# Two stages of a graph kernel, attention sums and distances, put into one block

## The chip, the cores and the metric

The kernel runs on one core of a Trainium2 chip. The metric is the device time of one execution in microseconds (us), lower is better. A core has TensorE (PE in the rows; PEld is its weight load), VectorE (DVE), ScalarE (ACT), GpSimd (POOL) and SyncE (SP), each with an instruction stream of its own that goes on in order; they wait for each other only through semaphores. DMAs are issued here by SP (plain copies) and by POOL (gathers and scatters with an index for each row).

## The reference

A graph network of two layers runs over 100,000 nodes of 64 features and 25,000 edges that are sorted by target node. The inputs of interest:

```python
edge_index = jnp.stack([src, dst])
x = _layernorm(x + _L0_gnn_ref(x, edge_index, edge_attr_16, ...), axis=-1)
x = _layernorm(x + _L1_gnn_ref(src, dst, x, edge_attr_3, ...), axis=-1)
```

Layer 0 is attention with 4 heads and a loop edge at each node: softmax over the edges of a target, the weighted sum of the source rows, a projection, ELU, and a layer norm. Layer 1 first makes a "distance" vector d for each edge from three numbers of it, and this needs nothing of layer 0:

```python
x = hood_coords / RADIUS
d = jax.nn.gelu(layer_norm(x @ Wd1 + bd1, g1, b1), approximate=False)
d = jax.nn.gelu(layer_norm(d @ Wd2 + bd2, g2, b2), approximate=False)
logits = w1[target] - w2[source] + d          # w1, w2, w3: features @ W1, W2, W3
e = jnp.exp(logits - seg_max[target])
a = e / denom[target]
out = jax.ops.segment_sum(a * (w3[source] + d), target, num_segments=m)
```

## The kernel before

The kernel is a row of stages. Each stage is a `Block`: inside it every engine has its own program, and at its end all five engines drain and meet at a barrier before any goes on. The stages are named by the prefix of their buffers:

- parameters, then `dense` (all nodes, and the edges' source and target rows gathered into the tile XT), then `weigh` (softmax weights of all edges), up to about 726 us;
- `first` (lines 882 to 1210): the attention sums of layer 0. 25 pairs of 2 x 512 edges, walked by `slots(PAIRS, 5, slot)`, software-pipelined so that in slot k each engine works on pairs k to k-4. TensorE spreads the weights and sums the heads (lines 999, 1007), VectorE forms products and segmented scans and the roots of the layer norm (line 1091 on; the root is eight small steps in `root_step`, lines 107 to 135, on a 128 x 16 tile), ScalarE makes exponentials, squares and copies. VectorE's last step on a pair is `finish` (line 1160), which writes the rows `xr`; it waits until the scatters that read the same buffer two pairs earlier have landed. POOL then sends 8 scatters of 128 rows (line 966) into the table `x1`, SP stores `xr` to `target_rows` (line 938). Both queues wait at their end for the last landing.
- `dist` (lines 1213 to 1372): the distances. 25 pairs again, `slots(PAIRS, 3, slot)`. SP loads 7 x 512 numbers (`ea`, line 1239). TensorE: `first` (line 1252), `second` (1259, 1263), `turn` (1270). ScalarE: `square` (1292) and `gelu` (1299, 1302). VectorE: `sum_squares` (1322), `add_eps` (1327), `root` (107 to 135), `norm` (1342). POOL has nothing to do. The result D is written over the first half of XT, whose rows the `first` stage has used up by then. The PSUM banks are those of `first`, used anew.
- `second` (from line 1375): layer 1. 50 units of 512 edges. POOL gathers rows of `x1` (line 1438) and scatters results to `out` (line 1444); TensorE, VectorE and ScalarE do logits, running maxima and sums.

The order on each engine is that of the program text. In the distances' slot of VectorE it is:

```python
for k in range(1, ROOT_STEPS + 1):
    if u.back(1).valid(PAIRS + 2):
        root(u.back(1), k)
if u.back(1).valid(PAIRS):
    norm(0, u.back(1))
...
if u.valid(PAIRS):
    sum_squares(0, u)
```

Of the kernel before, what the change touches and what calls it, by code (L numbers as in the profile page):

```python
# [23 lines left out]
N, E, F, H = 100000, 25000, 64, 4  # L24
EPS = 1e-5
# [120 lines left out]
def gnn(nc, x, gidx, drow, dblk, eaT, ea3, p64, p128, out):  # L146
# [11 lines left out]
    with ExitStack() as ctx:  # L158
# [723 lines left out]
        with ExitStack() as ph:  # L882
# [28 lines left out]
                 "a_staged", "b_staged", "cleared", "flagged"))  # L911
            block = ph.enter_context(nc.Block())
# [11 lines left out]
            def _(sp):  # L924
# [287 lines left out]
        with ExitStack() as dist:  # L1212
            D = XT[:, 0:PAIRS * COLS]
            with ExitStack() as ph:  # L1214
                sbp, semp = places(ph, "dist")

                ea = [sbp(f"ea{i}", [7, COLS]) for i in range(2)]
                sq = [sbp(f"sq{i}", [128, 8, F]) for i in range(2)]
                nrm = [sbp(f"nrm{i}", [128, 8, F]) for i in range(2)]
                d1 = sbp("d1", [128, COLS])  # L1220
                s2 = [sbp(f"s2{i}", [128, 8]) for i in range(2)]
                v, w, ta, tb = (sbp(n, [128, 16]) for n in ("v", "w", "ta", "tb"))

                pL, pT = [[bank[0], bank[1]], [bank[2], bank[3]]], [bank[4], bank[5]]
                ea_in = [semp(f"ea_in{i}") for i in range(2)]
                lin, sqd, smd, vmd, nmd, tnd, gld = ([semp(f"{n}{i}") for i in range(2)] for n in (
                    "linear_made", "squares_made", "squares_summed", "v_made", "normed", "turned", "gelu_made"))
                cleared, root_steps, roots_made = semp("cleared"), semp("root_steps"), semp("roots_made")
# [14 lines left out]

                @block.tensor
                def _(pe):
                    def first(u):
                        b = u.off % 2
                        pe.wait_ge(ea_in[b], u.halves(1) * 16)
                        atleast(pe, nmd[0], u.count(-1))
                        for j in range(4):  # L1250
                            c = slice(j * 128, (j + 1) * 128)
                            last = nc.tensor.matmul(pL[0][b][:, c], ea[b][:, c], Wd1[:, :], start=True, stop=True)
                        last.then_inc(lin[0], 1)

                    def second(u):
                        b = u.off % 2
                        pe.wait_ge(gld[0], u.count(1))
                        atleast(pe, nmd[1], u.count(-1))
                        nc.tensor.matmul(pL[1][b][:, :], ones[:, :], b2parts[:, :, :].rearrange("k j m -> k (j m)"),
                                         start=True, stop=False)  # L1260
                        for j in range(4):
                            c = slice(j * 128, (j + 1) * 128)
                            last = nc.tensor.matmul(pL[1][b][:, c], d1[:, c], Wd2[:, :], start=False, stop=(j == 3))
                        last.then_inc(lin[1], 1)

                    def turn(n, u):
                        pe.wait_ge(nmd[n], u.count(1))
                        atleast(pe, gld[n], u.count(0))
                        for j in range(4):
                            last = nc.tensor.transpose(  # L1270
                                pT[n][:, j * 128:(j + 1) * 128],
                                nrm[n][:, 2 * j:2 * j + 2, :].rearrange("p r f -> p (r f)"), ident)
                        last.then_inc(tnd[n], 1)

                    def slot(u):
                        if u.valid(PAIRS):
                            first(u)
                        if u.back(2).valid(PAIRS):
                            second(u.back(2))
                        if u.back(1).valid(PAIRS):  # L1280
                            turn(0, u.back(1))
                        if u.back(3).valid(PAIRS):
                            turn(1, u.back(3))

                    slots(PAIRS, 3, slot)

                @block.scalar
                def _(act):
                    def square(n, u):
                        act.wait_ge(lin[n], u.count(1))  # L1290
                        atleast(act, smd[n], u.count(0))
                        nc.scalar.activation(sq[n][:, :, :], pL[n][u.off % 2][:, :].rearrange("p (r f) -> p r f", f=F),
                                             ACT.Square, scale=F ** -0.5).then_inc(sqd[n], 1)

                    def gelu(n, u):
                        act.wait_ge(tnd[n], u.count(1))
                        if n == 0:
                            atleast(act, lin[1], u.count(0))
                            nc.scalar.activation(d1[:, :], pT[0][:, :], ACT.Gelu, bias=c128("b1"), scale=c128("g1"))\
                                .then_inc(gld[0], 1)  # L1300
                        else:
                            nc.scalar.activation(D[:, bass.ds(u.count(0) * COLS, COLS)], pT[1][:, :], ACT.Gelu,
                                                 bias=c128("b2"), scale=c128("g2")).then_inc(gld[1], 1)

                    def slot(u):
                        if u.valid(PAIRS):
                            square(0, u)
                        if u.back(2).valid(PAIRS):
                            square(1, u.back(2))
                        if u.back(1).valid(PAIRS):  # L1310
                            gelu(0, u.back(1))
                        if u.back(3).valid(PAIRS):
                            gelu(1, u.back(3))

                    slots(PAIRS, 3, slot)

                @block.vector
                def _(dve):
                    def sum_squares(n, u):
                        dve.wait_ge(sqd[n], u.count(1))  # L1320
                        atleast(dve, vmd[n], u.count(0))
                        nc.vector.tensor_reduce(s2[n][:, :], sq[n][:, :, :], AX.X, ALU.add).then_inc(smd[n], 1)

                    def add_eps(n, u):
                        dve.wait_ge(smd[n], u.count(1))
                        atleast(dve, roots_made, u.count(2 * n))
                        nc.vector.tensor_scalar(v[:, 8 * n:8 * n + 8], s2[n][:, :], EPS, None, ALU.add).then_inc(vmd[n], 1)

                    def root(u, k):
                        if k == 1:  # L1330
                            if u.valid(PAIRS):
                                dve.wait_ge(vmd[0], u.count(1))
                            atleast(dve, vmd[1], u.count(-1))
                        if k == ROOT_STEPS:
                            atleast(dve, nmd[0], u.count(0) if u.valid(PAIRS) else PAIRS)
                            atleast(dve, nmd[1], u.count(-2))
                        root_step(nc, dve, k, v[:, :], w[:, :], ta[:, :], tb[:, :], root_steps, u.count(0), roots_made)

                    def norm(n, u):
                        dve.wait_ge(roots_made, u.count(1 + 2 * n))  # L1340
                        atleast(dve, tnd[n], u.count(0))
# [460 lines left out]
```

## Time and profile before

| | |
|---|---|
| median of 3 runs | 1892.53 us (1890.7 to 1892.76) |
| profiled execution, its own time | 1893.11 us |
| its span, first to last instruction | 1891.2 us |
| mean granted TensorE clock | 0.838 of full speed |
| busy share | PE 74%, DVE 78%, ACT 43%, POOL 56% |
| stage `first` | about 726 to 1174.9 us |
| stage `dist` | 1174.9 to 1302.6 us |
| stage `second` | 1302.6 to 1891.2 us |

The profile is one execution with a start and a length for each instruction. "Idle before <- releaser" is the time in which an engine stood still ahead of an instruction, and what let it go. A name ending in q (POOLq, DVEq) is the engine's sequencer: drains, semaphores and branches are there, and so are the DMA issues of SP. Busy time of a matmul is modelled.

### The profile page before, as it was taken

The numbers are of one execution on the slowest core, as the hardware profiler recorded it, in microseconds if no ns is written. First come the engines' busy times: TensorE is split into PE (matmuls) and PEld (weight loads), VectorE is DVE, ScalarE is ACT, GpSimd is POOL, SyncE is SP. The second block draws the span as 40 slices with busy tenths as digits, with TensorE's granted clock in tenths as the row PEclk, the third lists the DMA queues.
The fourth block names the chain that finished last, engine by engine and source line by source line (L and its number), as shares of the span: only waits on it lengthen the run. The fifth ranks groups of instructions, "written<-read, shape, count | busy, mean of one in ns | idle before, by whom it ended". The sixth has DMA issues, their size and how long they took to land. (4 is left out here: it accounts for less than half of the span.)

```text
span 1891.2 us, 22589 instructions
## 1 busy us (share of the span) xinstructions
PE 1403.8 (74%) x5771; PEld 800.7 (42%) x5771; DVE 1471.6 (78%) x3112; ACT 822.6 (43%) x1870; POOL 1068.0 (56%) x1054
## 2 busy tenths in 40 slices
PE   6888888888886004888888880885877777777774
PEld 4666666656554000333333340773433333333332
DVE  3999999999997785788888871885877777777775
ACT  2878878888775001222222230553333333333332
POOL 3776777777674000155555555002677777777775
PEclk9999999999998556777777765887988888888887
DMA  3556665566656101011111110001222222222210
GB/s 91 174 187 189 193 185 184 185 191 192 190 180 140 46 0 37 20 44 44 44 44 43 43 40 19 4 4 41 51 51 48 49 50 52 55 50 51 51 41 15
DMA packets 163174, 156.87 MB, mean 83 GB/s; under 512 B 84788, under 2 KB 105403, under 8 KB 163048
## 3 DMA queue, kind: packets, MB, share of 16 engines
q1 hardware_dynamic: 131048, 125.34, 21.4%
q0 software_dynamic: 32000, 30.10, 8.1%
q8 instruction: 48, 0.79, 0.2%
q14 instruction: 78, 0.64, 0.1%
HBM read 71.30 MB, written 73.65 MB: 77 GB/s over the span
## 5 line engine op out<-in xcount | busy, mean ns | idle before, releaser
L428 POOL DMA_INDIRECT dense_pairs<-in_x_dram,gix x400 | 415.4, 1038 | 180.3 <-issue 127.2
L1438 POOL DMA_INDIRECT second_pairs<-x_table,gix x200 | 227.1, 1135 | 205.9 <-POOLq L1214 137.3
L1444 POOL DMA_INDIRECT out_dram<-second_orow,last_rows x200 | 213.3, 1066 | 73.5 <-issue 61.5
L454 PE MATMUL twin<-AC,dense_hb 128*128 128x256 f32 x784 | 193.3, 389 | 60.2 <-DVE dense_hb L606 60.2
L966 POOL DMA_INDIRECT x_table<-first_xr,first_stage x200 | 202.4, 1012 | 54.0 <-issue 53.7
L960 POOL COPY first_stage<-first_rows 128x4 int32<-128x4 int32 x50 | 10.0, 200 | 303.9 <-DVE first_xr L1160 173.7
L454 PEld LDWEIGHTS twin<-AC,dense_hb 128*128 128x128 f32 x784 | 141.3, 190 | 89.5 <-DVE dense_hb L606 74.3
L1007 PE MATMUL twin<-first_zb,Mstack 128*64 128x512 f32 x400 | 157.2, 876 | 0.0
L1091 DVE TENSOR_TENSOR first_zb<-twin,XT 128x512 f32<-128x512 f32 x200 | 130.6, 685 | 21.5 <-PE twin L999 20.4
L1593 DVE TENSOR_TENSOR_SCAN second_xe<-second_goes,second_xe,twin 64x512 f32<-64x512 bf16 x50 | 64.3, 1286 | 94.2 <-PE twin L1475 94.0
L999 PE MATMUL twin<-first_wt,headsel 24*128 24x512 bf16 x200 | 73.8, 494 | 81.2 <-DVE first_zb L1091 43.6
L1475 PE MATMUL twin<-prm,second_pairs 128*128 128x128 f32 x200 | 40.6, 336 | 119.7 <-DMA second_pairs<-x_table,gix 119.7
L446 PE MATMUL bank<-dense_xT,Mblk 128*128 128x512 f32 x196 | 107.0, 628 | 11.4 <-ACT dense_xT L542 11.4
L1073 ACT ACTIVATE first_q<-first_yc 128x512 f32<-128x512 f32 x25 | 15.7, 630 | 227.8 <-DVE first_yc L1152 227.8
L462 PE MATMUL bank<-prm,dense_xT 128*128 128x128 f32 x784 | 106.9, 279 | 5.4 <-DVE dense_yc L650 2.0
L462 PEld LDWEIGHTS bank<-prm,dense_xT 128*128 128x128 f32 x784 | 95.7, 192 | 12.8 <-DVE dense_yc L650 12.8
L999 PEld LDWEIGHTS twin<-first_wt,headsel 24*128 24x128 bf16 x200 | 14.4, 95 | 194.7 <-DVE first_zb L1091 135.6
L1562 ACT ACTIVATE second_decay<-bank 128x512 f32<-128x512 f32 x50 | 29.9, 597 | 134.8 <-PE bank L1500 88.5
L1568 ACT ACTIVATE second_sqr<-second_cen 128x256 f32<-128x256 f32 x50 | 20.8, 416 | 144.6 <-DVE second_cen L1659 144.6
L606 DVE SCALAR_TENSOR_TENSOR dense_hb<-dense_xT,nbeta,dense_gb 128x512 f32<-128x512 f32 x98 | 73.7, 752 | 11.9 <-DVE dense_gb L600 1.0
L1475 PEld LDWEIGHTS twin<-prm,second_pairs 128*128 128x128 f32 x200 | 26.2, 165 | 131.0 <-DMA second_pairs<-x_table,gix 130.5
L1499 PE MATMUL bank<-second_top,prm 128*128 128x512 f32 x100 | 78.1, 873 | 0.0
(267 smaller groups left out, 3518.1 us busy)
## 6 DMA issues: line engine op xcount, KB each, us to landing
dense_rows<-in_x_dram SPq DMA_DIRECT2D x98, 256.0 KB
x_table<-dense_xr SPq DMA_DIRECT2D x98, 256.0 KB, 3.0
out_dram<-dense_orow SPq DMA_DIRECT2D x98, 256.0 KB, 3.4
XT<-dense_turned SPq DMA_DIRECT2D x50, 256.0 KB, 2.6
dense_pairs<-in_x_dram,gix POOLq DMA_INDIRECT x400
target_rows<-first_xr SPq DMA_DIRECT2D x50, 128.0 KB, 2.2
second_pairs<-target_rows SPq DMA_DIRECT2D x50, 128.0 KB, 3.2
second_mask<-mask_rows SPq DMA_DIRECT2D x50, 128.0 KB, 2.9
```

Of the source, the lines that this page charges most:

```text
L428: pool.indirect_dma_start(out=pairs[b][:, j % 4, F * (j // 4):F * (j // 4) + F], out_offset=None, in_=x, in_offset=bass.IndirectOffsetOnAx ...
L446: nc.tensor.matmul(pP[:, :], Mblk[:, :], xT[u.off % 4][:, :], start=True, stop=True).then_inc(p_made, 1)
L454: last = nc.tensor.matmul(pGC[b][:, j * 256:(j + 1) * 256], hb[b][:, j * 128:(j + 1) * 128], AC[:, :], start=True, stop=True)
L462: last = nc.tensor.matmul(pX[:, c], xT[u.off % 4][:, c], Cm, start=True, stop=True)
L606: nc.vector.scalar_tensor_tensor(hb[b][:, :], xT[u.off % 4][:, :], nbeta[:, :], gb[:, :], ALU.add, ALU.add)\
L966: pool.indirect_dma_start(out=x1, out_offset=bass.IndirectOffsetOnAxis(ap=stage[b][:, 4 * s + j:4 * s + j + 1], axis=0), in_=xr[b][:, 2 * ...
L999: nc.tensor.matmul(pB[n % 2][:, :], headsel[32 * s:32 * s + 24, h, :], wt[b][32 * s:32 * s + 24, :], start=True, stop=True).then_inc(sprea ...
L1007: nc.tensor.matmul(pY[b][64 * s:64 * s + 64, :], Mstack[:, h, :], zb[n % 4][:, :], start=(h == 0), stop=(h == H - 1)).then_inc(z_used, 1)
L1091: nc.vector.tensor_tensor(zb[n % 4][:, :], pB[n % 2][:, :], XT[:, columns(u, 1 - n % 2)], ALU.mult)\
L1438: pool.indirect_dma_start(out=pairs[u.off % 4][:, j, 0:F], out_offset=None, in_=x1, in_offset=bass.IndirectOffsetOnAxis(ap=gix[:, 8 * u.of ...
L1444: pool.indirect_dma_start(out=out, out_offset=bass.IndirectOffsetOnAxis(ap=last_rows[:, 4 * u.off + j:4 * u.off + j + 1], axis=0), in_=oro ...
L1499: nc.tensor.matmul(pF[:, :], ident, top[b][:, 0:COLS], start=False, stop=False)
```

## The change

The block of `dist` is gone as a block. Its buffers and semaphores are set up beside those of `first` (some get a prefix `d_`, since both stages have a `v`, a `w` and so on), and its programs for TensorE, ScalarE and VectorE are put behind those of `first` within one block. Both still walk their own slots to the end, in the same order with the same waits; between them there is no drain, no barrier and no branch on any engine. SP's program is merged by hand: the loads of `ea` for pairs 0 and 1 are issued at the start of the attention sums, behind the first `load`, and those for pairs 2 to 24 behind SP's last store. POOL's program is that of `first`. The stage `second` is only indented less. The barrier ahead of it stays.

```diff
@@ -909,6 +909,21 @@
+            dsb, dsem = places(ph, "dist")
+            D = XT[:, 0:PAIRS * COLS]
+
+            ea = [dsb(f"ea{i}", [7, COLS]) for i in range(2)]
+            d_sq = [dsb(f"sq{i}", [128, 8, F]) for i in range(2)]
+            nrm = [dsb(f"nrm{i}", [128, 8, F]) for i in range(2)]
+            d1 = dsb("d1", [128, COLS])
+            d_s2 = [dsb(f"s2{i}", [128, 8]) for i in range(2)]
+            d_v, d_w, d_ta, d_tb = (dsb(n, [128, 16]) for n in ("v", "w", "ta", "tb"))
+
+            pL, pT = [[bank[0], bank[1]], [bank[2], bank[3]]], [bank[4], bank[5]]
+            ea_in = [dsem(f"ea_in{i}") for i in range(2)]
...
             block = ph.enter_context(nc.Block())
@@ -938,15 +953,24 @@
+                def load_distances(u):
+                    atleast(sp, lin[0], u.count(-1))
+                    sp.dma_start(ea[u.off % 2][:, :], ea3[:, bass.ds(u.count(0) * COLS, COLS)])\
+                        .then_inc(ea_in[u.off % 2], 16)
+
                 def slot(u):
                     if u.static() and u.count(0) == 0:
                         load(u)
+                        for p in range(2):
+                            load_distances(Unit(0, p))
                     if u.back(-1).valid(PAIRS):
                         load(u.back(-1))
                     if u.back(4).valid(PAIRS):
                         store(u.back(4))
 
                 slots(PAIRS, 5, slot)
+                for p in range(2, PAIRS):
+                    load_distances(Unit(0, p))
                 for b in range(2):
                     sp.wait_ge(stored[b], 32 * ((PAIRS + 1 - b) // 2))
 
@@ -1209,512 +1233,480 @@
                 slots(PAIRS, 5, slot)
 
 
-        with ExitStack() as dist:
-            D = XT[:, 0:PAIRS * COLS]
-            with ExitStack() as ph:
-                sbp, semp = places(ph, "dist")
...
-                block = ph.enter_context(nc.Block())
-
-
-
-                @block.sync
-                def _(sp):
-                    def slot(u):
-                        if not u.valid(PAIRS):
-                            return
-                        atleast(sp, lin[0], u.count(-1))
-                        sp.dma_start(ea[u.off % 2][:, :], ea3[:, bass.ds(u.count(0) * COLS, COLS)])\
-                            .then_inc(ea_in[u.off % 2], 16)
-
-                    slots(PAIRS, 3, slot)
...
+            @block.tensor
+            def _(pe):
+                def first(u):
+                    b = u.off % 2
+                    pe.wait_ge(ea_in[b], u.halves(1) * 16)
+                    atleast(pe, nmd[0], u.count(-1))
...
+                def slot(u):
+                    if u.static() and u.count(0) == 0:
+                        nc.vector.memset(d_v[:, :], 1.0).then_inc(d_cleared, 1)
+                        dve.wait_ge(d_cleared, 1)
...
-            with ExitStack() as ph:
-                sbp, semp = places(ph, "second")
...
+        with ExitStack() as ph:
+            sbp, semp = places(ph, "second")
```

The functions of the distances' engines are otherwise those printed above, with the new names.

## Rows read from the trace of the kernel before

**Rows 1.** Page, part 1: busy us (share), instructions, by engine.
```profile
PE 1403.8 (74%) x5771; PEld 800.7 (42%) x5771; DVE 1471.6 (78%) x3112; ACT 822.6 (43%) x1870; POOL 1068.0 (56%) x1054
```

**Rows 2.** Windows: length, busy us by engine, granted clock, DMA share, GB/s.
```profile
821.00:1110.00 289.00, 257.33 (x911) 109.30 (x911) 237.40 (x528) 83.37 (x128) 152.92 (x180) 0.71 0.16 43
1135.00:1176.00 41.00, 0.38 (x2) 0.08 (x1) 5.14 (x17) 0.63 (x1) 24.67 (x28) 0.54 0.09 21
1176.70:1189.90 13.20, 10.80 (x45) 9.53 (x46) 7.37 (x26) 5.21 (x7) 0.00 (x0) 0.50 0.02 5
1189.90:1302.60 112.70, 94.12 (x582) 78.07 (x581) 98.26 (x340) 62.32 (x95) 0.00 (x0) 0.86 0.01 3
...
1360.00:1860.00 500.00, 379.02 (x1098) 179.13 (x1096) 366.23 (x702) 158.88 (x440) 391.02 (x352) 0.87 0.22 48
```

**Rows 3.** Timeline, end of the sums to first distances: start, length.
```profile
1134.74 0.63 PE L1028 MATMUL bank<-prm,first_xd 128*128 128x128 f32 x2
...
1136.91 0.63 ACT L1073 ACTIVATE first_q<-first_yc 128x512 f32<-128x512 f32 x1 [7.08 <-DVE first_yc L1152]
...
1146.45 0.69 DVE L1160 TENSOR_TENSOR first_xr<-first_yc,first_wf 128x512 f32<-128x512 f32 x1 [5.50 <-DMA x_table<-first_xr,first_stage]
...
1174.95 5.86 SPq L1239 DMA_DIRECT2D dist_ea<-in_ea_dram  x4
1175.04 0.07 DVE L1348 MEMSET dist_v<- 128x16 f32 x1 [27.89 <-PEq L882]
...
1176.73 3.78 PE L1252 MATMUL twin<-Wd,dist_ea 7*128 7x128 f32 x16 [41.35 <-DMA dist_ea<-in_ea_dram]
1178.84 0.60 ACT L1292 ACTIVATE dist_sq<-twin 128x512 f32<-128x512 f32 x1 [41.30 <-PE twin L1252]
1179.54 0.69 DVE L1322 TENSOR_REDUCE dist_s<-dist_sq 128x8 f32<-128x512 f32 x1 [4.43 <-ACT dist_sq L1292]
...
1181.16 1.28 ACT L1299 ACT_TABLE_LOAD   x1
...
1183.92 1.35 PEld L1252 LDWEIGHTS twin<-Wd,dist_ea 7*128 7x128 f32 x6 [0.33 <-issue]
...
1184.03 0.78 ACT L1299 ACTIVATE dist_d<-bank,prm 128x512 f32<-128x512 f32 x1 [1.59 <-PE bank L1270]
```

**Rows 4.** Line 882, end of the sums' block: ns min/median/max, starts.
```profile
L882 POOLq COMPARE_BRANCH  x1: 43/43/43, 1167.3 to 1167.3; - x1
L882 POOLq DRAIN  x1: 7237/7237/7237, 1167.5 to 1167.5; - x1
...
L882 DVEq EVENT_SEMAPHORE  x1: 21/21/21, 1174.9 to 1174.9; - x1
```

**Rows 5.** Timeline, first root step of three distance slots.
```profile
1189.91 0.17 DVE L121 TENSOR_SCALAR dist_ta<-dist_v 128x16 int32<-128x16 int32 x1
...
1195.01 0.17 DVE L121 TENSOR_SCALAR dist_ta<-dist_v 128x16 int32<-128x16 int32 x1
...
1199.56 0.17 DVE L121 TENSOR_SCALAR dist_ta<-dist_v 128x16 int32<-128x16 int32 x1
```

**Rows 6.** Line 1214, end of the distances' block.
```profile
L1214 ACTq EVENT_SEMAPHORE  x1: 17/17/17, 1302.6 to 1302.6; - x1
```

**Rows 7.** Timeline of the SP queue after 1145.
```profile
1147.17 0.91 SPq L938 DMA_DIRECT2D target_rows<-first_xr  x2
```

**Rows 8.** Line 938, stores of xr: us from issue to landing.
```profile
DMA to landing us min/median/max: 2.0/2.2/3.5
```

**Rows 9.** Line 127, a root step, in both stages.
```profile
L127 DVE TENSOR_TENSOR dist_ta<-dist_ta,dist_v x27: 174/175/176, 1181.1 to 1298.6; 128x16 f32<-128x16 f32 x27
L127 DVE TENSOR_TENSOR first_ta<-first_ta,first_v x26: 174/244/250, 761.5 to 1139.6; 128x16 f32<-128x16 f32 x26
```

**Rows 10.** Groups by line, 836 to 1175: busy us, mean ns, idle.
```profile
L966 POOL DMA_INDIRECT x_table<-first_xr,first_stage x176 | 178.1, 1012 | 47.6 <-issue 47.6
```

**Rows 11.** Waits of POOL, 1303 to 1360: total, times, longest us.
```profile
POOL second_pairs L1438 <- PE twin L1489: 6.1, 2, 3.6
```

More of the change, by code:

```diff
@@ L911, in gnn @@
                  "a_staged", "b_staged", "cleared", "flagged"))
+            dsb, dsem = places(ph, "dist")
[8 more added lines that the diff above has]
+            ea_in = [dsem(f"ea_in{i}") for i in range(2)]
+            lin, sqd, smd, vmd, nmd, tnd, gld = ([dsem(f"{n}{i}") for i in range(2)] for n in (
+                "linear_made", "squares_made", "squares_summed", "v_made", "normed", "turned", "gelu_made"))
+            d_cleared, d_root_steps, d_roots_made = dsem("cleared"), dsem("root_steps"), dsem("roots_made")
             block = ph.enter_context(nc.Block())
@@ new lines, in _, with second, turn @@
+            @block.tensor
[4 more added lines that the diff above has]
+                    atleast(pe, nmd[0], u.count(-1))
+                    for j in range(4):
+                        c = slice(j * 128, (j + 1) * 128)
+                        last = nc.tensor.matmul(pL[0][b][:, c], ea[b][:, c], Wd1[:, :], start=True, stop=True)
+                    last.then_inc(lin[0], 1)
+                def second(u):
+                    b = u.off % 2
+                    pe.wait_ge(gld[0], u.count(1))
+                    atleast(pe, nmd[1], u.count(-1))
+                    nc.tensor.matmul(pL[1][b][:, :], ones[:, :], b2parts[:, :, :].rearrange("k j m -> k (j m)"),
+                                     start=True, stop=False)
+                    for j in range(4):
+                        c = slice(j * 128, (j + 1) * 128)
+                        last = nc.tensor.matmul(pL[1][b][:, c], d1[:, c], Wd2[:, :], start=False, stop=(j == 3))
+                    last.then_inc(lin[1], 1)
+                def turn(n, u):
+                    pe.wait_ge(nmd[n], u.count(1))
+                    atleast(pe, gld[n], u.count(0))
+                    for j in range(4):
+                        last = nc.tensor.transpose(
+                            pT[n][:, j * 128:(j + 1) * 128],
+                            nrm[n][:, 2 * j:2 * j + 2, :].rearrange("p r f -> p (r f)"), ident)
+                    last.then_inc(tnd[n], 1)
+                def slot(u):
+                    if u.valid(PAIRS):
+                        first(u)
+                    if u.back(2).valid(PAIRS):
+                        second(u.back(2))
+                    if u.back(1).valid(PAIRS):
+                        turn(0, u.back(1))
+                    if u.back(3).valid(PAIRS):
+                        turn(1, u.back(3))
+                slots(PAIRS, 3, slot)
@@ new lines, in _, with square, gelu, slot @@
+            @block.scalar
+            def _(act):
+                def square(n, u):
+                    act.wait_ge(lin[n], u.count(1))
+                    atleast(act, smd[n], u.count(0))
+                    nc.scalar.activation(d_sq[n][:, :, :], pL[n][u.off % 2][:, :].rearrange("p (r f) -> p r f", f=F),
+                                         ACT.Square, scale=F ** -0.5).then_inc(sqd[n], 1)
+                def gelu(n, u):
+                    act.wait_ge(tnd[n], u.count(1))
+                    if n == 0:
+                        atleast(act, lin[1], u.count(0))
+                        nc.scalar.activation(d1[:, :], pT[0][:, :], ACT.Gelu, bias=c128("b1"), scale=c128("g1"))\
+                            .then_inc(gld[0], 1)
+                    else:
+                        nc.scalar.activation(D[:, bass.ds(u.count(0) * COLS, COLS)], pT[1][:, :], ACT.Gelu,
+                                             bias=c128("b2"), scale=c128("g2")).then_inc(gld[1], 1)
+                def slot(u):
+                    if u.valid(PAIRS):
+                        square(0, u)
+                    if u.back(2).valid(PAIRS):
+                        square(1, u.back(2))
+                    if u.back(1).valid(PAIRS):
+                        gelu(0, u.back(1))
+                    if u.back(3).valid(PAIRS):
+                        gelu(1, u.back(3))
+                slots(PAIRS, 3, slot)
```

746 lines of the change are left out of this document (334 added, 412 removed).

## The prediction

> **What bounds the kernel now.** I began with the page: TensorE is busy for 74% of the span and VectorE for 78% [rows 1]. Neither is full, so the stage decides, and I cut the span at the barriers. The windows [rows 2] show what each stretch is. In the attention sums (821 to 1110) TensorE is busy for 257.3 of 289 us at a granted clock of 0.71. From 1135 to 1176 nearly nothing happens but on POOL: of 41 us TensorE works 0.4, ScalarE 0.6, VectorE 5.1, POOL 24.7. In the steady distances (1189.9 to 1302.6) VectorE is the fullest at 98.3 of 112.7 us, with POOL at zero. In the last stage, 1360 to 1860, POOL is busy for 391.0 of 500 us, and most of the rest is the gap between two issues.
>
> So the change is about the stretch 1135 to 1176. The timeline there [rows 3] tells who has finished what. TensorE's last matmul of the sums starts at 1134.74 and takes 0.63; ScalarE's last square starts at 1136.91 and takes 0.63. VectorE stands 5.5 us for a landing of scatters, then runs `finish` of the last pair at 1146.45, 0.69 us, so it is done at 1147.14. Only POOL goes on: it passes its last branch at 1167.3 and then drains for 7.24 us [rows 4]. At 1.3 us for a scatter (below), the 20 us from 1147.3 to 1167.3 are some 15 of its 200 scatters. All engines leave the barrier at 1174.9. VectorE stood idle for 27.9 us, for nothing that it needs.
>
> Then the pipeline of the distances fills: load of `ea` issued at 1174.95, matmul at 1176.73, square at 1178.84, and VectorE's first sum of squares at 1179.54 [rows 3]. From there VectorE paces the stage: a slot is 5.10 us (1189.91 to 1195.01) where TensorE has the half clock, and 4.55 us (1195.01 to 1199.56) where it has the full one [rows 5].
>
> **The change, part by part.**
>
> *The barrier between the stages goes.* POOL's tail (to 1174.9) no longer holds anybody. What is late next is VectorE's own stream: it can't start the distances before `finish` ends at 1147.14, since its program is in order, although TensorE and ScalarE could have begun at 1135.4 and 1137.5.
>
> *The fill of the pipeline is moved ahead.* `ea` for pairs 0 and 1 lies in SBUF from the start of the sums. TensorE does the first products of both at about 1135.4, ScalarE the first square at about 1137.5; both lie under VectorE's wait for the scatters. So VectorE, behind `finish`, needs only its memset (0.07 us [rows 3]) and a hand-off of some 0.1 us (as from the square that ends at 1179.44 to the sum at 1179.54 [rows 3]). Its first sum of squares starts at 1147.14 + 0.07 + 0.1 = 1147.3. Before it was 1179.54. The gain is 1179.54 - 1147.3 = 32.2 us: 27.9 of barrier and 4.4 of filling.
>
> *From that sum on, the chain is the one of before.* The second square waits for VectorE's sum, the table load for gelu (1.28 us from 1181.16) lies ahead of a gelu that starts at 1184.03 because TensorE's transposes end there, so 1.6 us of the wait behind the load are spare. Both keep their distance to 1179.54, and the load costs nothing; if that cover were gone it would be at most 1.3 us, once.
>
> *SP's loads.* Two small issues more behind the first `load` delay the second `load` by some 2 x 0.46 us (the stores' issues as the nearest row [rows 7]), a whole slot before it is used: nothing. The load for pair 2 is queued behind the last two stores, which SP issues from 1147.17 for 0.91 us [rows 7], so it goes out at 1148.1. Before, issue to first matmul took 1.78 us (1174.95 to 1176.73), so it is there at 1149.9. TensorE asks for it at 1183.92 - 32.2 = 1151.7. 1.8 us are spare. If instead it has to follow the stores to their landing (3.5 us at the longest [rows 8], so from 1147.6 to 1151.1, and then another 1.8), it comes 1.2 us late: 0 to 1.2, and I take 0. Loads 3 and on have their waits satisfied earlier than before.
>
> *POOL's scatters now run beside the distances.* Some 15 remain at 1147.3. Beside a busy VectorE a scatter took 1.012 us in the mean [rows 10]; with the gap of 47.6 / 176 that is 1.3 each, so POOL is out of its drain at about 1174.9 as before, and the next barrier comes some 95 us later. The other direction: line 127 of the root takes 175 ns with POOL idle and 244 ns in the median beside POOL [rows 9]. Four slots overlap with the scatters; 4 x 0.07 = 0.3 us at most, on the path; I take 0 and keep 0.3 for the range.
>
> The Trainium skill speaks against this overlap: "SBUF — State Buffer", section "A bandwidth-pool intuition that's wrong", says that a DMA issued by GpSimd waits for a shared port while VectorE holds it, and has such a DMA at about 3.1 us beside VectorE instead of 0.62 alone. The row of 1.012 us does not agree. As an estimate by that page's figure POOL would leave its drain at about 1147 + 15 x 3.4 + 8.5 = 1207, still some 60 us before the barrier, so the sum is the same by the page and by the row.
>
> *The end.* The distances' block ends as before: everybody is released at 1302.6 [rows 6], now 32.2 earlier, at 1270.4. POOL's first gather of the last stage waits for that barrier alone, and so the last stage starts 32.2 us earlier and is POOL's own pace.
>
> **The sum.** Profiled execution 1893.11 (span 1891.2 and 1.9 around it) - 32.2 = 1860.9. That execution is 0.6 above the median of the runs shown, so I forecast a median of **1860.3 us**. The term that can move is TensorE's clock. It was at 0.50 from 1176.7 to 1189.9, with 10.8 us of matmul work [rows 2]. TensorE's pause is now some 14 us instead of 41, with eight small matmuls ahead of it. Between nothing (it comes back at the half clock as before) and half of the 10.8 us, 5.4 (full clock at once) plus 0.55 for one more slot, I take nothing, since the pause is there still and the work behind it is the same. The start of the last stage can move too: from 1303 to 1360 POOL waited 6.1 us for TensorE [rows 11]; I allow 2 of it either way.
>
> **The rivals.**
> - *Full clock early in the distances.* For it: a shorter pause. Against: behind its pause TensorE ran 13 us at 0.50 [rows 2], and what it runs now is the same. Up to 6.0 us more, half of it likely: 1857.
> - *Half clock for most of the distances.* The clock in that stage is 0.86 [rows 2], carried by dense work that does not change. If it stays at half, 23 slots lose 5.10 - 4.55 = 0.55 each: 12.7, and 1873.
> - *The change does nothing:* something other than the barrier holds the distances until POOL is done, such as the scatters' landing. I find no such semaphore in the distances' waits. 1892.5.
> - *POOL becomes the last one.* It decides when POOL leaves its drain after 1270.4: 15 scatters would have to take (1270.4 - 8.5 - 1147.3) / 15 = 7.6 us each, against 1.3. The time would then be over 1860.3 by 15 x the excess.
> - *Slower: the last stage loses the clock.* It has 0.87, with TensorE at 379.0 of 500 us [rows 2]. TensorE then needs 379.0 x 0.87 / c at a clock c. To be slower than 1896.3 (0.2% over before) it has to lose 36 us in those 500, and this is so below c = 330 / 536 = 0.62. At 0.50 it would be 660 us, a loss of 160, and the time 2020. The sums run at 0.71, so a low clock does occur here, but 9 us without matmuls ahead of this stage are there now too, and nothing in it changes.
>
> **How the numbers follow.** Chances: forecast (a gain of 28 to 35) 0.84; full clock early 0.06; half clock 0.04; nothing gained 0.03; POOL last 0.01, which would mostly still be a gain; slower by the last stage's clock 0.02. The range that holds 8 in 10 takes the forecast with its bounds: down by half of the clock's 6.0 and some of the last stage's 2, up by 1.2 for the late load, 0.3 for the port and 2 for the last stage, with 1 us of spread between runs: 1856 to 1865. Within 0.2% is 3.8 us, about what a measurement of this kernel can tell from no change. Faster: 0.84 + 0.06 + 0.04 + 0.01 = 0.95; same: 0.03; slower: 0.02.
>
> **What would show it right or wrong.** Right: TensorE's line of the distances' first products at 1135 to 1137; ScalarE's first square before 1138; VectorE's first sum of squares within 0.3 us behind `finish`; POOL's drain of 7.2 us at the end of the block, lying beside the distances; some 95 us from the end of that drain to the barrier, where it was 127.7; the barrier at 1270.4; the last stage as long as before (588.6 us). Wrong: a wait of TensorE for `ea` in slot 2, a second table load, root slots longer than 5.1 us, a scatter over 1.5 us, or a last stage more than 3 us longer.

## The result and the profile after

The changed kernel takes 1860.4 us in the median of 8 runs (1857.2 to 1863.89), the kernel before 1892.12 us (1887.66 to 1895.98). The ratio is 0.9835, with a 95% interval of 0.9822 to 0.9848, so the gain by the ratio is 31.2 us (28.8 to 33.7); the two medians lie 31.7 apart. The profiled execution of the changed kernel took 1860.38 us with a span of 1858.5, against 1893.11 and 1891.2.

The timeline of the changed kernel around the joint of the two stages (start and length in us), which answers to [rows 3]:

```profile
1135.84 2.38 PE L1244 MATMUL twin<-Wd,dist_ea 7*128 7x128 f32 x16
...
1137.99 0.58 ACT L1284 ACTIVATE dist_sq<-twin 128x512 f32<-128x512 f32 x1
...
1146.96 0.69 DVE L1184 TENSOR_TENSOR first_xr<-first_yc,first_wf 128x512 f32<-128x512 f32 x1 [5.47 <-DMA x_table<-first_xr,first_stage]
...
1147.60 0.07 DVE L1340 MEMSET dist_v<- 128x16 f32 x1
1147.71 0.69 DVE L1314 TENSOR_REDUCE dist_s<-dist_sq 128x8 f32<-128x512 f32 x1
...
1148.49 0.60 ACT L1284 ACTIVATE dist_sq<-twin 128x512 f32<-128x512 f32 x1 [9.92 <-DVE dist_s L1314]
1148.63 9.99 SPq L958 DMA_DIRECT2D dist_ea<-in_ea_dram  x4
...
1149.10 1.28 ACT L1291 ACT_TABLE_LOAD   x1
...
1152.13 2.07 PE L1244 MATMUL twin<-Wd,dist_ea 7*128 7x128 f32 x8
1152.24 0.78 ACT L1291 ACTIVATE dist_d<-bank,prm 128x512 f32<-128x512 f32 x1 [1.85 <-PE bank L1262]
```

TensorE goes on to the distances at 1135.84, ScalarE at 1137.99, in the time in which VectorE waits for the scatters (5.47 us). `finish` starts at 1146.96, the first sum of squares at 1147.71: 0.75 us from the one to the other, where it was 1179.54 - 1146.45 = 33.09. That is 32.34 us of the 32.7 by which the span fell. The table load and gelu stand where they stood against the sum: 1152.24 - 1147.71 = 4.53, before 1184.03 - 1179.54 = 4.49. TensorE's products for pair 2 start at 1152.13, 3.5 us behind their load's issue, with no wait for a DMA.

The end of the merged block, in the same view as [rows 4] and [rows 6]:

```profile
L882 POOLq COMPARE_BRANCH  x1: 43/43/43, 1167.9 to 1167.9; - x1
L882 POOLq DRAIN  x1: 7237/7237/7237, 1168.0 to 1168.0; - x1
...
L882 DVEq DRAIN  x1: 723/723/723, 1268.8 to 1268.8; - x1
...
L882 DVEq EVENT_SEMAPHORE  x1: 21/21/21, 1271.6 to 1271.6; - x1
```

POOL's drain (the time in which its queue empties at the end of a block) is there as before, 7.24 us, but from 1168.0 to 1175.2, and nobody waits for it; the barrier comes at 1271.6. The waits of the trace (total, times, longest) say the same from POOL's side, which stood 137.3 us at the barrier before:

```profile
POOL second_pairs L1430 <- POOLq L882: 105.7, 1, 105.7
```

Two windows (length, busy time of PE, PEld, DVE, ACT and POOL, clock, DMA share, GB/s) answer to [rows 2], the steady distances and 500 us of the last stage:

```profile
1158.10:1271.60 113.50, 89.06 (x579) 73.31 (x577) 98.54 (x340) 62.41 (x94) 6.74 (x7) 0.92 0.02 4
...
1329.00:1829.00 500.00, 380.32 (x1108) 179.86 (x1108) 368.11 (x709) 158.85 (x440) 389.39 (x352) 0.87 0.21 48
```

The last stage is the one of before: POOL 389.4 of 500 us (391.0), clock 0.87 (0.87). The steady distances had a clock of 0.92 where it was 0.86 [rows 2], and they did not get shorter by it.

By stages, from the marks of the two traces (VectorE's first memset of the sums, the start of the last `finish`, the first sum of squares, VectorE's first memset of the last stage, the end):

| | before | after | difference |
|---|---|---|---|
| up to the sums | 726.33 | 725.28 | -1.05 |
| sums to `finish` | 420.12 | 421.68 | +1.56 |
| `finish` to the first sum of squares | 33.09 | 0.75 | -32.34 |
| from there to the last stage | 123.19 | 124.03 | +0.84 |
| last stage | 588.47 | 586.76 | -1.71 |
| span | 1891.2 | 1858.5 | -32.7 |

The 0.84 is in the slots. The first four, counted from the first root step of each, took 3.23, 6.25, 4.79 and 5.58 us, where the kernel before had 3.19, 6.25, 5.10 and 4.55: 0.76 more. Three lines stand for them here:

```profile
1158.12 0.17 DVE L121 TENSOR_SCALAR dist_ta<-dist_v 128x16 int32<-128x16 int32 x1
...
1162.91 0.17 DVE L121 TENSOR_SCALAR dist_ta<-dist_v 128x16 int32<-128x16 int32 x1
...
1168.49 0.17 DVE L121 TENSOR_SCALAR dist_ta<-dist_v 128x16 int32<-128x16 int32 x1
```

5.58 us from 1162.91 to 1168.49 is a slot at the half clock: its eight first products took 2.07 us instead of 1.15, and TensorE was busy for all of it. Before, the slot of 5.10 had been the last of these. POOL's scatters are not what makes it long: with POOL idle beside the distances the fourth slot took 5.85 us in barrier_loads_ahead, 5.83 in wait_landing, 5.95 in tail_before and 5.62 in landed_ahead, all described below. A later slot, at 1209.52, took 4.73 us instead of 4.56 with POOL idle as well; it comes again, at 4.73 to 4.85 us, in every merged version but wait_landing, and why is open.

Apart from that, some small instructions of VectorE are longer beside POOL's scatters. Groups of VectorE from 1147.6 to 1168 (count, busy us, mean ns):

```profile
L1319 DVE TENSOR_SCALAR dist_v<-dist_s 128x8 f32<-128x8 f32 x6 | 1.2, 212 | 0.1
L123 DVE TENSOR_SCALAR dist_tb<-dist_ta 128x16 int32<-128x16 int32 x4 | 0.9, 226 | 0.1
...
L127 DVE TENSOR_TENSOR dist_ta<-dist_ta,dist_v 128x16 f32<-128x16 f32 x4 | 0.7, 175 | 0.1
```

Line 1319 takes 166 ns and line 123 takes 175 ns where POOL is idle; 6 x 0.046 + 4 x 0.051 = 0.5 us of busy time. Line 127, which reads two tensors and from which the prediction had its bound [rows 9], did not stretch here, though it had in the sums. The 0.5 us come mostly from two instructions:

```profile
1152.08 0.35 DVE L123 TENSOR_SCALAR dist_tb<-dist_ta 128x16 int32<-128x16 int32 x1
...
1154.87 0.69 DVE L1314 TENSOR_REDUCE dist_s<-dist_sq 128x8 f32<-128x512 f32 x1 [0.39 <-ACT dist_sq L1284]
...
1162.25 0.55 DVE L1319 TENSOR_SCALAR dist_v<-dist_s 128x8 f32<-128x8 f32 x2
```

The first cost nothing: its 0.18 us more are taken off the wait for ScalarE behind it, 0.39 us where it was 0.57, and the slot is 6.25 us in both kernels. The second (two instructions in 0.55 us, elsewhere 0.29) shows in its slot, 4.79 us instead of 4.56. So some 0.2 us are on the path.

"SBUF — State Buffer", section "SBUF: two separate sides" of the Trainium skill, says that VectorE and GpSimd share a pair of ports that is locked for a whole instruction, and that VectorE's instructions in a two-port mode are among those that take it. Stretched instructions fit such a lock; that these run in a two-port mode no run here shows, and line 121, of the same kind, took 175 ns here. The scatters themselves were not slowed:

```profile
L990 POOL DMA_INDIRECT x_table<-first_xr,first_stage x15 | 14.9, 996 | 4.3 <-issue 4.3
```

996 ns each, against 993 in the same 20 us of the kernel before, when VectorE stood still.

### The profile page after: what moved, and what is told of

Read it like the earlier page. It is cut to its first block and busy times, and to the rows that moved or that the text cites. A ratio compares the mean times of both kernels' runs of the same rounds, so it can differ in the third digit from the quotient of the medians.

```text
span 1858.5 us, 22578 instructions
## 1 busy us (share of the span) xinstructions
PE 1399.7 (75%) x5771; PEld 795.3 (43%) x5771; DVE 1471.9 (79%) x3112; ACT 822.6 (44%) x1870; POOL 1064.6 (57%) x1054
```

## The experiments

For each run the table gives the median, the ratio to the kernel before in the same job with its 95% interval, and two lengths from its trace: the start of the last `finish` to the first sum of squares (negative where the sum comes first), and from there to the last stage. The stages ahead of `finish` vary by some 3 us each way between these traces, and the last one from 584.5 to 590.6, without any edit in them; so the two lengths tell more than a single time.

| run | median us | ratio (95%) | finish to sum | sum to last stage |
|---|---|---|---|---|
| before | 1892.12 | 1 | 33.09 | 123.19 |
| changed | 1860.4 | 0.9835 (0.9822 to 0.9848) | 0.75 | 124.03 |
| merged_again | 1860.84 | 0.9834 (0.9811 to 0.9856) | 0.75 | 126.82 |
| loads_late | 1867.19 | 0.9874 (0.9853 to 0.9896) | 6.75 | 122.95 |
| barrier_loads_ahead | 1891.61 | 1.0003 (0.9989 to 1.0017) | 31.38 | 124.58 |
| wait_landing | 1880.9 | 0.9941 (0.9921 to 0.9961) | 21.02 | 124.10 |
| tail_before | 1933.68 | 1.0214 (1.0194 to 1.0234) | 74.67 | 125.31 |
| tail_merged | 1866.53 | 0.9867 (0.9838 to 0.9896) | 0.75 | 127.74 |
| landed_ahead | 1894.01 | 1.0009 (0.9994 to 1.0023) | 34.46 | 124.27 |
| pe_kept_busy | 1861.79 | 0.9828 (0.9807 to 0.985) | 0.75 | 124.04 |
| pe_busy_longer | 1862.22 | 0.9832 (0.9818 to 0.9845) | 0.75 | 124.36 |
| early | 1856.04 | 0.98 (0.9776 to 0.9824) | -8.02 | 123.97 |
| early_again | 1852.45 | 0.9787 (0.9774 to 0.98) | -7.93 | 123.95 |
| early_busy | 1854.62 | 0.9802 (0.9789 to 0.9816) | -7.34 | 125.04 |

**The changed kernel again, as a base.**

> The changed kernel once more, as the base of the three runs beside it. Expected 1860.4 us, 31.7 under the kernel before.

1860.84. Its distances took 2.8 us more than those of the first profile, with two slots of 5.84 and 5.95 us among slots of 4.56. Behind the second slot of 6.25, such slots of 5.6 us or more turn up not at all, once or twice in these traces, at 1.0 to 1.4 us each, so the length from the first sum to the last stage is known to some 3 us only. Its first four slots took 19.14 us together, 19.09 in the kernel before.

**Is the filling part of the gain?**

```diff
                     if u.static() and u.count(0) == 0:
                         load(u)
-                        for p in range(2):
-                            load_distances(Unit(0, p))
...
-                for p in range(2, PAIRS):
+                for p in range(PAIRS):
                     load_distances(Unit(0, p))
```

> Merged block, but all loads of ea behind SP's last store, none ahead. My theory (4.4 us of the gain are the filling of the pipeline, which lay under VectorE's wait for scatters): the first load goes out at 1148.6, its matmul runs at 1150.4, the square at 1152.5, VectorE's first sum at 1153.2 instead of 1147.7, and the time is 5.5 us over the merged kernel: 1865.9. Rival (the barrier was all of the gain, the filling is hidden anyway or made up for in the slots behind): 1860.4, within 1 us of the merged kernel.

1867.19, 6.4 over the base of the same job; the intervals of the two ratios just touch, so the timeline has to show it:

```profile
1148.23 0.69 DVE L1182 TENSOR_TENSOR first_xr<-first_yc,first_wf 128x512 f32<-128x512 f32 x1 [5.50 <-DMA x_table<-first_xr,first_stage]
...
1149.90 12.08 SPq L958 DMA_DIRECT2D dist_ea<-in_ea_dram  x5
...
1152.17 3.78 PE L1242 MATMUL twin<-Wd,dist_ea 7*128 7x128 f32 x16 [15.01 <-DMA dist_ea<-in_ea_dram]
...
1154.98 0.69 DVE L1312 TENSOR_REDUCE dist_s<-dist_sq 128x8 f32<-128x512 f32 x1 [6.03 <-ACT dist_sq L1282]
```

VectorE is done at 1148.9 and gets its first square at 1154.98. The load is issued at 1149.90 and its first matmul starts 2.27 us later (1.78 before, when nothing was in flight). So the filling is a term of its own, 6.0 us here, where the load also queues behind the two stores. The rival that only the barrier counts falls.

**Is it the loads rather than the barrier?** The merged program is cut in two blocks again, and only the loads for pairs 0 and 1 stay in the first.

```diff
-            block = ph.enter_context(nc.Block())
+            held = ExitStack()
+            block = held.enter_context(nc.Block())
...
+            held.close()
+            block = ph.enter_context(nc.Block())
+
+            @block.sync
+            def _(sp):
+                for p in range(2, PAIRS):
+                    ...
```

> Two blocks with the barrier between them as before, but ea for pairs 0 and 1 loaded in the first block. My theory (the barrier with POOL's tail and drain is the gain, the load alone saves its 1.8 us): the first matmul starts at the barrier, 1175.0, and the time is 1890.3, 1.8 under the kernel before. Rival (the loads ahead of time do most of it): near 1860.

```profile
1177.06 3.75 PE L1254 MATMUL twin<-Wd,dist_ea 7*128 7x128 f32 x16 [39.68 <-PEq L1235]
1177.10 0.07 DVE L1350 MEMSET dist_v<- 128x16 f32 x1 [27.94 <-PEq L1235]
...
1179.84 0.69 DVE L1324 TENSOR_REDUCE dist_s<-dist_sq 128x8 f32<-128x512 f32 x1 [2.67 <-ACT dist_sq L1294]
```

The matmul starts with the barrier and not 1.8 us behind it, and `finish` to sum is 31.38 instead of 33.09, a gain of 1.7. The time shows nothing (1.0003, 0.9989 to 1.0017), as the interval is 5 us wide. The barrier keeps all of its cost but those 1.7 us, so the loads are not what the change gained by.

**What is the barrier made of?** One wait in the merged kernel, ahead of VectorE's distances, on the landing of all scatters:

```diff
+                        for b in range(2):
+                            dve.wait_ge(scattered[b], 128 * ((PAIRS + 1 - b) // 2))
                         nc.vector.memset(d_v[:, :], 1.0).then_inc(d_cleared, 1)
```

> Merged block, but VectorE waits ahead of the distances until all scatters have landed (no drain, no barrier). My theory (the barrier was made of 20.2 us of scatters and their landing, 7.2 us of POOL's drain, and behind it 4.4 of filling): the first sum starts at 1168.1, 20.4 later, and the time is 1880.8, still 11.3 under the kernel before. Rival (the drain is only the tail of the landing, so that waiting for the landing costs it too): 1888.

```profile
1166.18 0.07 DVE L1342 MEMSET dist_v<- 128x16 f32 x1 [20.22 <-DMA x_table<-first_xr,first_stage]
1166.29 0.69 DVE L1314 TENSOR_REDUCE dist_s<-dist_sq 128x8 f32<-128x512 f32 x1
```

```profile
L882 POOLq COMPARE_BRANCH  x1: 43/43/43, 1166.2 to 1166.2; - x1
L882 POOLq DRAIN  x1: 7237/7237/7237, 1166.3 to 1166.3; - x1
```

VectorE is let go 20.22 us late, in the same 0.1 us in which POOL passes its wait, and POOL's drain of 7.24 us comes behind. 1880.9 as expected. So the 32.3 us are: 20.3 of scatters and landing (21.02 - 0.75), and 12.1 (33.09 - 21.02) of POOL's drain, 7.2, the filling, about 4.6 (1174.95 to 1179.54), and some 0.3 of branch and barrier. The rival that the drain is a part of the landing falls.

**Is POOL's tail hidden, and only there?** POOL's tail is what it has still to send and to wait for when the other engines are done. POOL repeats the last 8 scatters four times, in the merged kernel and in the one before:

```diff
                 for b in range(2):
                     pool.wait_ge(scattered[b], 128 * ((PAIRS + 1 - b) // 2))
+                for again in range(4):
+                    scatter(Unit(0, PAIRS - 1), 0)
+                    scatter(Unit(0, PAIRS - 1), 1)
+                    pool.wait_ge(scattered[0], 128 * ((PAIRS + 1) // 2) + 128 * (again + 1))
```

> The kernel before, with the same four repetitions of the last 8 scatters ahead of its barrier. My theory (every microsecond of POOL's tail is on the path there): 1892.1 + 46 = 1938. Rival (part of the tail is hidden): less than 40 us more.

> Merged block, and POOL repeats the 8 scatters of the last pair four times, each repetition behind the landing of the one before: some 46 us more of POOL's tail. My theory (POOL's tail is hidden under the distances, with 96 us to spare): 1860.4, unchanged. Rival (scatters beside the distances cost VectorE time through the port they share): the 32 scatters lie beside some 10 slots, 0.1 us each as in the four slots of the merged kernel, so 1 us more; and 1 us or more per scatter would show as 1890.

POOL's branch and drain in the kernel before with the longer tail:

```profile
L882 POOLq COMPARE_BRANCH  x1: 43/43/43, 1211.9 to 1211.9; - x1
L882 POOLq DRAIN  x1: 3317/3317/3317, 1212.0 to 1212.0; - x1
```

and in the merged kernel with it:

```profile
L882 POOLq COMPARE_BRANCH  x1: 43/43/43, 1213.5 to 1213.5; - x1
L882 POOLq DRAIN  x1: 3317/3317/3317, 1213.7 to 1213.7; - x1
```

The branch comes 44.6 us later than in the kernel before (1211.9 against 1167.3), but the drain is 3.32 instead of 7.24 us. The difference, 40.7, is what the time shows: 1933.68 - 1892.37 = 41.3. I had 46, and the drain was the part that I took for fixed. In the merged kernel the same tail costs 4.7 us over the median of pe_kept_busy, of the same job, or 6.1 by the ratio to the changed kernel's, instead of 41. Most of it is hidden, but "unchanged" is missed, though the intervals of the two ratios overlap. The eleven slots from 1168.3 took 4.56 to 4.85 us, together 1.6 more than at 4.56; 0.2 of that is in the slot that takes 4.73 us in the changed kernel too. The stretched instructions are mostly of the same two kinds as above (VectorE from 1168.5 to 1210):

```profile
L123 DVE TENSOR_SCALAR dist_tb<-dist_ta 128x16 int32<-128x16 int32 x9 | 2.1, 228 | 0.3
L121 DVE TENSOR_SCALAR dist_ta<-dist_v 128x16 int32<-128x16 int32 x8 | 1.8, 221 | 0.9
```

228 and 221 ns, where the changed kernel has 175 in that stretch. The rest of the 3.7 us between the first sum and the last stage is a half-clock slot of 5.96 us (1.4) and what differs from run to run; that all of it is due to the tail is not shown.

**Can the drain be had shorter?** In both runs with the 3.32 us drain a landing was waited for shortly ahead of the last scatters. The kernel before, with such a wait:

```diff
                     stage_part(u.back(-1), 0, a_staged)
+                    if u.count(0) == PAIRS - 1:
+                        pool.wait_ge(scattered[0], 128 * ((PAIRS + 1) // 2) - 64)
+                        pool.wait_ge(scattered[1], 128 * (PAIRS // 2))
                     scatter(u, 1)
```

> The kernel before, with one wait more on POOL: ahead of the last 4 of its 200 scatters it waits until the 196 ahead of them have landed (about 1.3 us). POOL's drain at the barrier was 7.24 us in seven kernels and 3.32 us in the two that repeated scatters with such waits between. Theory (the drain is long for what the last scatters left behind them, so a landing ahead of the last few shortens it): 3.3 us, and the time 1.3 - 3.9 = 2.6 us under the kernel before, 1889.5. Rival (it hangs on something else in those kernels): 7.24 us, and 1.3 us slower, 1893.5.

```profile
L882 POOLq COMPARE_BRANCH  x1: 43/43/43, 1169.0 to 1169.0; - x1
L882 POOLq DRAIN  x1: 7237/7237/7237, 1169.2 to 1169.2; - x1
```

7.24 us, and 1894.01: the theory falls. What makes the drain 3.32 us in the other two stays open.

**Does the clock make the first slots long?** TensorE's pause is filled with matmuls whose result nobody reads.

```diff
                     if u.valid(PAIRS):
                         first(u)
+                    if u.count(0) == 1:
+                        for _ in range(36):
+                            nc.tensor.matmul(bank[3][:, :], ones[:, :], b2parts[:, :, :].rearrange("k j m -> k (j m)"),
+                                             start=True, stop=True)
```

> Merged block, and TensorE runs 36 extra bf16 matmuls (96 rows x 512 columns, into a bank that nobody reads) behind its two first products, in the 13 us in which it otherwise waits for VectorE. My theory: the distances then begin at the full clock; the slots that took 6.25 and 5.58 us come down towards 4.6 to 5, and the time is 1.5 to 3 us under the merged kernel: 1858. Rival (the clock in the first slots costs nothing, since VectorE paces them): 1860.4. If the clock doesn't rise the extra work ends 2.6 us late: 1863.

Windows, as above:

```profile
1138.20:1147.70 9.50, 8.02 (x38) 3.45 (x36) 3.57 (x13) 0.48 (x1) 7.65 (x10) 1.00 0.18 43
1147.70:1151.20 3.50, 0.00 (x0) 0.00 (x0) 3.12 (x14) 1.88 (x2) 2.89 (x3) 0.88 0.39 94
1151.20:1154.80 3.60, 3.57 (x14) 2.93 (x15) 3.01 (x11) 1.20 (x2) 2.83 (x5) 0.50 0.06 14
```

The clock was 1.00 while they ran, which made them twice as short as I had allowed for; TensorE then stood for 5.0 us and came back at 0.50. The first slots are those of the changed kernel to 0.02 us, and this run says nothing on the question. With 56 instead of 36:

> As the run with 36 extra matmuls in TensorE's pause, but 56 of them. With 36 the granted clock was 1.00 while they ran, they were done in 7.94 us (0.22 each), and 5.0 us of pause were left, behind which the clock was 0.50 again. 56 last 12.3 us, to about 1150.6, and leave 0.6. Theory A (the first slots are long because of the half clock): clock near 1.00 from 1151 to 1158, the slots of 6.25, 4.79 and 5.58 us come down, 2 to 3 us together: 1858. Theory B (they are long because the chain turn, gelu, second product, square goes once around before VectorE can go on, and the clock is a small part of it): 6.25 comes down to some 5.5, all in all 1 us: 1860.

```profile
1147.70:1151.20 3.50, 2.83 (x18) 1.82 (x17) 3.12 (x13) 1.81 (x3) 2.73 (x5) 1.00 0.23 57
1151.20:1154.80 3.60, 3.35 (x17) 2.70 (x17) 3.22 (x11) 1.90 (x3) 2.98 (x4) 0.60 0.07 16
1154.80:1158.10 3.30, 3.30 (x16) 2.98 (x15) 2.93 (x9) 0.60 (x1) 2.53 (x3) 0.50 0.06 10
```

```profile
1150.13 0.17 DVE L121 TENSOR_SCALAR dist_ta<-dist_v 128x16 int32<-128x16 int32 x1
...
1154.24 0.32 DVE L121 TENSOR_SCALAR dist_ta<-dist_v 128x16 int32<-128x16 int32 x1
```

Now the distances begin at the full clock, and the second slot takes 4.11 us instead of 6.25: it was the half clock that made it long, by 2.1 us. In the changed kernel TensorE was busy for all of those 6.25 us. But by 1154.8 the clock is at 0.50, the next slot takes 5.68 instead of 4.79, and a later one 5.95. From sum to last stage it is 124.36, against 124.03: in this trace all of it is given back. Whether the extra matmuls bring the later long slots is not shown, as merged_again has two of 5.84 and 5.95 us without them. The time, 1862.22, is not under the merged kernel's. Of the two theories the first had the cause of the long slot right and the gain wrong, the second the total right and the cause wrong.

**The next wait.** VectorE's 5.5 us ahead of the last `finish` are now the largest hole at the joint. `finish` of pair 24 is put into slot 2 of the distances, and SP's loads for pairs 2 and 3 ahead of its last store:

```diff
-                slots(PAIRS, 5, slot)
-                for p in range(2, PAIRS):
+                slots(PAIRS, 3, slot)
+                for p in range(2, 4):
+                    load_distances(Unit(0, p))
+                store(Unit(0, PAIRS - 1))
+                for p in range(4, PAIRS):
                     load_distances(Unit(0, p))
...
-                slots(PAIRS, 5, slot)
+                slots(PAIRS, 3, slot)
+                last_step.append(lambda: finish(Unit(0, PAIRS - 1)))
...
                     if u.valid(PAIRS):
                         sum_squares(0, u)
+                    if u.count(0) == 2:
+                        last_step[0]()
```

> Merged block, and VectorE goes on to the distances before its last finish step, which it does in slot 2 of the distances, between two sums where it stood 1.6 us; SP loads ea for pairs 2 and 3 ahead of its last store. My theory (VectorE's program order behind the wait for scatters is the next bound): first sum at 1141.6 instead of 1147.7, finish free of cost in a gap, everything behind it 6.1 earlier: 1854.3. Rival (POOL, now given its last rows some 4 us later, or the clock, takes it back): 1858 to 1861.

> The kernel in which VectorE goes on to the distances before its last finish step, once more, beside the runs of this call. If the gain over the merged kernel is real (4.8 us between the medians of the first job, intervals that touch): 1854 to 1857 again and a ratio near 0.980. If it was spread between runs: 1860.

```profile
1141.73 0.17 DVE L1195 TENSOR_TENSOR first_wf<-first_w,firsts 128x8 f32<-128x8 f32 x1
...
1141.95 0.69 DVE L1319 TENSOR_REDUCE dist_s<-dist_sq 128x8 f32<-128x512 f32 x1
...
1149.36 0.69 DVE L1319 TENSOR_REDUCE dist_s<-dist_sq 128x8 f32<-128x512 f32 x1 [0.58 <-ACT dist_sq L1289]
1149.97 0.68 DVE L1188 TENSOR_TENSOR first_xr<-first_yc,first_wf 128x512 f32<-128x512 f32 x1
...
1151.61 0.69 DVE L1319 TENSOR_REDUCE dist_s<-dist_sq 128x8 f32<-128x512 f32 x1 [0.96 <-ACT dist_sq L1289]
```

The first sum starts 0.2 us behind the last step of the sums' slot 27. `finish` runs at 1149.97, between two sums; the wait that was 1.56 us there (1.6 in both kernels) is 0.96. 1856.04 and 1852.45, ratios 0.98 and 0.9787, against 0.9835 and 0.9834: 4.8 us under the merged kernel in the one job; in the other, where the changed kernel itself did not run, 8 us under its 1860.4. 6.1 was expected. In the first job the intervals of the two ratios overlap (0.9776 to 0.9824 against 0.9811 to 0.9856); in the second that of this version (0.9774 to 0.98) lies below all of the merged kernel's. This version beats both kernels.

With 28 extra matmuls in its pause:

> The early version with 28 extra matmuls (6.2 us) in TensorE's pause, which there lasts from 1138.6 to 1145.5. By theory A of the longer busy run 2 to 3 us under the early version: 1853. By theory B no more than 1 us under it: 1855.

1854.62: the second slot fell from 6.25 to 5.11, and two of 5.9 us came behind, where early and early_again have none. It is 2.2 us over early_again, of the same job, with intervals that overlap. Nothing is gained here either, as theory B had it.

## Why the prediction was right, and where it was not

- *The path at the joint* came as written: first products at 1135.84 (1135.4 said), first square at 1137.99 (1137.5), `finish` to sum 0.75 us (0.85), table load and gelu at their old distance, no wait for `ea`, POOL's drain beside the distances. One link behind the first sum was read wrongly: in the kernel before, the second square, at 1180.55, waited 1.11 us for TensorE's products at the half clock and not for VectorE's sum; in the changed one, where these products are done early, it waits for the sum. It changed nothing in the time. wait_landing and loads_late show that the gain is the sum of parts that the prediction named: tail, drain, filling.
- *The sum.* 32.2 us said; 32.34 measured between the two marks, 32.7 in the span, 31.2 (28.8 to 33.7) by the ratio. 1860.3 against 1860.4: the closeness is partly luck, as the stages before and behind moved by -1.05, +1.56 and -1.71 with no edit in them.
- *The term of the port* was taken as 0 with a bound of 0.3 us from line 127. The stretch fell on other instructions, lines 123 and 1319, at 0.5 us of busy time, of which some 0.2 are on the path in the changed kernel's trace. So the bound held there, for instructions that it was not worked out from. By the slot it was too low in places: 0.07 us in the prediction, 0.14 in the mean of ten slots of tail_merged (1.4 us), 0.2 in two slots of early (4.76 and 4.75). For a DMA from GpSimd beside a VectorE copy the Trainium skill has 3.1 us ("SBUF — State Buffer", section "A bandwidth-pool intuition that's wrong"); here the scatters took 0.996.
- *A sign of being wrong that occurred.* "Root slots longer than 5.1 us" were to show the prediction wrong, and a slot of 5.58 us came. It was a poor sign: such slots come with POOL idle too (5.62 to 5.95 in four runs), and the 6.25 us slot was already there in the kernel before.
- *The clock.* "Comes back at the half clock as before" held: 0.50 from 1151.2 to 1154.8. It was 0.50 up to 1157, 0.99 in the 3 us behind, and 0.50 again from 1163 to 1165, where before it was 0.50 from 1176.7 to 1192: another order of long and short slots, 0.76 us longer in sum. The most that a full clock could give was put at 6.0 us, "half of it likely". pe_busy_longer had the full clock at the start and gained 2.1 us in one slot and nothing in all. That rival's price was wrong: it counted what TensorE saves there and not what is lost again behind. The price of the other one, half clock for most of the distances, was too low: 0.55 us for a slot was read from the slot of 5.10, in which the clock rose on the way. Slots in which TensorE was busy throughout, at a mean clock of 0.55 to 0.61, took 5.58 to 6.25 us, 1.0 to 1.7 over 4.56; as an estimate from these, 23 such slots would have lost 24 to 39 us and not 12.7, the whole gain or most of it.
- *The barrier of the distances* was due at 1270.4 and came at 1271.6: 0.5 from `finish`, which was later in that execution, and 0.8 from the slots.
- *The last stage.* Its pace and clock did not change (0.87 and 0.87), so the rival on the slow side did not occur. The rival that nothing is gained did not either; only a wait put in by hand (wait_landing) brought POOL's tail back.

## What to carry to other kernels

A barrier between two stages costs what its slowest engine has left to do, here 20 us of scatters that nobody needed until a stage later, plus that engine's drain, plus the filling of the next pipeline. Look for it as a stretch in which one engine alone is busy; it can be summed from the profile before the change, and it goes away when each engine's programs are put behind each other and the first loads are issued ahead. When it is gone, look at the in-order wait just ahead of the joint: moving one step that waits for a DMA behind work that doesn't gave 5 to 8 us more.

## What the runs showed of the hardware that was not expected

- POOL's drain behind 200 scatters took 7.237 us to the nanosecond in all twelve traces that have 200, and 3.317 in the two that repeated scatters. Behind the 400 gathers of the `dense` stage it was 0.041.
- Beside POOL's scatters in the distances single small TENSOR_SCALAR instructions of VectorE are stretched: line 1319 took up to 432 ns where its median is 172, line 123 once 0.35 us, and in tail_merged lines 121 and 123 had means of 221 and 228 ns instead of 175. Others are rare: line 131, with one tensor read twice, once took 0.23 us in early. Line 127, which reads two tensors, took 175 ns as without. In the sums of the kernel before that line had a median of 244 ns [rows 9], in those of the changed kernel 175; why is open.
- TensorE's clock: with TensorE busy through the pause (pe_busy_longer) it was granted at 1.00 up to 1151.2, and then it was 0.60 and 0.50 in the next two stretches of the distances, though TensorE was busy for 3.35 of 3.6 and 3.30 of 3.3 us in them.
